# A graph network kernel: the first node groups' splits and products put among the sums of the last edge pairs

### Which function is being tuned?

```python
h = relu(layernorm(x))                                   # 1250 nodes x 512
e = concat([h[src], h[dst], edge_attr])                  # 20000 edges, sorted by dst
m = mish(mish(e @ W1 + b1) @ W2 + b2)
agg = segment_sum(m, dst)
u = mish(concat([h, agg]) @ W3 + b3)
x1 = x + layernorm(h + u @ W4 + b4) * gamma + beta
h2 = relu(layernorm(x1))
mean = segment_sum(h2[src], dst) / max(deg, 1)
out = x1 + layernorm(h2 @ Ws + mean @ Wn + bias) * gamma1 + beta1
```

### What was edited?

In the sorted arm, pairs 77 and 78 and the first two node groups are interleaved on VectorE and TensorE. VectorE splits the aggregate of group 0 once pair 75 is added, and of group 1 once pair 77 is added; Ws and Wn are split and the u of group 0 is made before pair 78 is added. TensorE makes the z3 product of group 0 ahead of the sums of pair 77, and that of group 1 ahead of the sums of pair 78. ScalarE's second mish of pair 77 waits for the addition of pair 75 and no longer for the z2 of pair 78. The loads of node rows and three vectors wait for the last z1, the stores of the adjacency for its last addition, and GpSimd's additions of b4 and beta0 only for those loads. A fourth condition on the first window of the last four pairs (it has to lie in the last group) chooses the arm. So that the buffers don't overlap, their addresses are moved, and the low part of the adjacency in the other arm has one buffer for two. The diff leaves out the addresses, semaphore names and the ends of both arms.

```diff
--- before
+++ after
+LAST_PAIRS = 4
...
+            last_group = float((NG - 1) * GW)
+            dve.tensor_scalar(flags[:, 3 * BLOCKS - 1 - APART:], base_b[0:1, PAIRS - LAST_PAIRS:PAIRS - LAST_PAIRS + 1],
+                              last_group, None, ALU.is_lt).then_inc(s_ix, 1)
...
-            sp.wait_ge(s_edge_done, 1)
-            sp.wait_ge(s_pe_edge, 1)
+            sp.wait_ge(s_pre1, PAIRS)
...
-            for k in ("b4", "beta0", "gamma0", "bias1"):
+            for k in ("b4", "beta0", "gamma0"):
                 sp.dma_start(vec[k][:], v[k].partition_broadcast(P)).then_inc(s_vec, 16)
+            sp.wait_ge(s_adj_done, 1)
             for n in range(NT):
                 sp.dma_start(adj_d[n].rearrange("p (a e) -> p a e", a=NT),
                              adjT[:, :, n * P:(n + 1) * P]).then_inc(s_adjst, 16)
+            sp.wait_ge(s_edge_done, 1)
+            sp.dma_start(vec["bias1"][:], v["bias1"].partition_broadcast(P)).then_inc(s_bias, 16)
...
-            pool.wait_ge(s_edge_done, 1)
...
-            act.wait_ge(s_pre2, 2 * PAIRS)
+            act.wait_ge(s_read, 1)
             step(mm, 2, first=False)
-            act.wait_ge(s_read, 1)
+            act.wait_ge(s_read, 2)
             step(mm, 3, first=False)
...
                 step(mm, 3, ea=False)
-                step(mm, 4, ea=False, last=True)
                 if sorted_tiles:
+                    dve.wait_ge(s_adj, PAIRS)
+                    dve.sem_inc(s_adj_done, 1)
+                    add(mm, 1)
+                    dve.wait_ge(s_agg, PAIRS - 3)
+                    dve.sem_inc(s_read, 1)
+                    h1_low(mm, 4)
+                    cap2(mm, 3)
+                    hots(mm, 3)
+
+                    dve.wait_ge(s_h1s, PAIRS)
+                    agg_high(0)
+                    agg_low(0)
+                    z2_bias(mm, 4)
                     add(mm, 2)
-                dve.sem_inc(s_read, 1)
-                cap2(mm, 4)
-                if sorted_tiles:
+                    dve.wait_ge(s_agg, PAIRS - 2)
+                    dve.sem_inc(s_read, 1)
+                    tail2(mm, 3)
+                    cap2(mm, 4)
                     hots(mm, 4)
-                tail2(mm, 4)
-                for c in (3, 4):
-                    if sorted_tiles:
-                        add(mm, c)
-                    else:
+                    add(mm, 3)
+                    dve.wait_ge(s_msg, 2 * PAIRS - 2)
+                    z3_in(0)
+                    dve.wait_ge(s_agg, PAIRS - 1)
+                    agg_high(1)
+                    agg_low(1)
+                    dve.wait_ge(s_pre2, 2 * PAIRS)
+                    split_w(6)
+                    low_w(6)
+                    tail2(mm, 4)
+                    split_w(7)
+                    u_out(0)
+                    u_low(0)
+                    low_w(7)
+                    add(mm, 4)
+                    dve.wait_ge(s_agg, PAIRS)
+                    dve.sem_inc(s_edge_done, 1)
+                else:
+                    dve.sem_inc(s_read, 1)
+                    step(mm, 4, ea=False, last=True)
+                    dve.sem_inc(s_read, 1)
+                    cap2(mm, 4)
+                    tail2(mm, 4)
+                    for c in (3, 4):
                         every_window(mm, c)
-                dve.wait_ge(s_agg, PAIRS if sorted_tiles else ET * NT + 1)
+                    dve.wait_ge(s_agg, ET * NT + 1)
...
-            def nodes2_all():
+            def first_groups():
+                dve.wait_ge(s_pre2, 2 * PAIRS)
                 agg_high(0)
                 agg_low(0)
-                split_w(6)
-                low_w(6)
-                split_w(7)
                 z3_in(0)
                 agg_high(1)
                 agg_low(1)
-                low_w(7)
+                split_w(6)
+                low_w(6)
                 u_out(0)
                 u_low(0)
+                split_w(7)
+                low_w(7)
+
+            def nodes2_all():
                 one_ahead_static(nodes2)
...
                 add_up(mm, 0)
-                add_up(mm, 1)
-                add_up(mm, 2)
+                if sorted_tiles:
+                    pe.wait_ge(s_h1, 2 * PAIRS)
+                    z3_product(0)
+                    add_up(mm, 1)
+                    nodes2_all(lambda: add_up(mm, 2))
+                else:
+                    add_up(mm, 1)
+                    add_up(mm, 2)
 
...
+            def nodes2_all(last_sums):
+
+                def nodes2(g, ahead, behind):
+                    if ahead:
+                        z3_product(g + 1)
+                    if behind:
+                        h2_turned(g - 1)
+                    else:
+                        last_sums()
+                    pe.wait_ge(s_us, g + 1)
+                    split_done(pe, "W4")
+                    for j in range(2):
+                        since(pe, s_y, 2 * g)
+                        square(psum[:, 2 + j, :], u_hi, u_lo, "W4", j * P).then_inc(s_o4, 1)
+                    if behind:
+                        y_product(g - 1)
+                        q_product(g - 1)
+
                 one_ahead_static(nodes2)
                 h2_turned(NG - 1)
```

More of the change, by code:

```diff
@@ L132, in build @@
         max_row = sb("max_row", [1, BLOCKS], I32)
-        flags = sb("flags", [1, 3 * BLOCKS - 1 - APART])
+        flags = sb("flags", [1, 3 * BLOCKS - APART])
         span_max = sb("span_max", [1, 1], I32)
@@ L157, in build @@
         top[0] = phase
+        r2 = [sb("r20", [P, 2, D])]
+        zb = [sb("zb0", [P, 2, D])]
+        onehot = [sb(f"onehot{j}", [P, P]) for j in range(4)]
         r1_at = top[0]
         r1 = sb("r1", [P, 2, D])
-        r2 = [sb(f"r2{q}", [P, 2, D]) for q in range(2)]
-        zb = [sb(f"zb{q}", [P, 2, D]) for q in range(2)]
+        r2.append(sb("r21", [P, 2, D]))
+        zb.append(sb("zb1", [P, 2, D]))
         h1f_at = top[0]
         h1f = sb("h1f", [P, 2, D])
-        onehot = [sb(f"onehot{j}", [P, P]) for j in range(4)]
         adj_at = top[0]
@@ L172, in build @@
                                          offset=w3a_lo_at + q * C * GW * 4) for q in range(2)]
+        b2b = sb("b2b", [P, 2, D])
         ea_st = [sb(f"ea_st{q}", [P, GW], F32R) for q in range(2)]
@@ L177, in build @@
         idx_ab = [sb(f"idx_ab{h}", [P, 2, 4], I32) for h in range(2)]
-        b2b = sb("b2b", [P, 2, D])
         top[0] = phase
+        x1t = [sb(f"x1t{k}", [P, D]) for k in range(4)]
+        vec = {"bias1": sb("vec_bias1", [P, D])}
+        assert top[0] == r1_at
         g_hi = sb("g_hi", [P, C, GW], F32R)
+        r3 = sb("r3", [P, 2, D])
+        z3 = sb("z3", [P, 2, D])
+        assert top[0] == h1f_at
         g_lo = sb("g_lo", [P, C, GW], F32R)
[L184 to L190, removed]
+        assert top[0] == adj_at
         y_lo = sb("y_lo", [P, NT, D], F32R)
@@ L193, in build @@
         assert top[0] == adj_at + NT * NP * 2
-        xt.append(sb("xt1", [P, D]))
+        u_at = top[0]
+        u_lo = sb("u_lo", [P, C, GW], F32R)
+        u_hi = sb("u_hi", [P, C, GW], F32R)
+        xt = [sb(f"xt{j}", [P, D]) for j in range(2)]
         ht = [sb(f"ht{j}", [P, D]) for j in range(2)]
-        x1t = [sb(f"x1t{k}", [P, D]) for k in range(4)]
-        vec = {k: sb(f"vec_{k}", [P, D]) for k in ("b4", "beta0", "gamma0", "bias1")}
+        vec.update({k: sb(f"vec_{k}", [P, D]) for k in ("b4", "beta0", "gamma0")})
         h2o = [nc.alloc_sbuf_tensor_at(f"h2o{j}", [P, D], F32, offset=w1c_at + j * D * 4) for j in range(2)]
@@ L203, in build @@
         rs2 = sb("rs2", [P, 2, 4])
-        top[0] = phase
+        top[0] = r1_at
         adj_f = [sb(f"adj_f{b}", [P, NP], F32R) for b in range(2)]
         vec.update({k: sb(f"vec_{k}", [P, D]) for k in ("gamma1", "beta1")})
-        adj_l = [sb(f"adj_l{b}", [P, NP], F32R) for b in range(2)]
         assert top[0] <= adj_at
+        adj_l = nc.alloc_sbuf_tensor_at("adj_l", [P, NP], F32R, offset=u_at)
         src_f = nc.alloc_sbuf_tensor_at("src_f", [P, 4 * QUADS], F32, offset=r1_at)
@@ L234, in build @@
         s_vec = sem("vectors_in")
+        s_bias = sem("bias1_in")
         s_vec4 = sem("last_vectors_in")
@@ L299, in build @@
         s_agg = sem("segment_added")
-        s_read = sem("last_but_two_messages_read")
+        s_read = sem("late_messages_read")
         s_edge_done = sem("agg_complete")
-        s_pe_edge = sem("pe_edges_done")
+        s_adj_done = sem("adjacency_complete")
         s_ghi = sem("agg_hi")
@@ L625, in rows @@
                     pool.tensor_tensor(xt[j][:], xt[j][:], vec["beta0"][:], ALU.add).then_inc(s_xb, 1)
-            pool.wait_ge(s_vec, 64)
+            pool.wait_ge(s_vec, 48)
             for g in range(NG):
@@ L925, in _ @@
             dve.tensor_tensor(flags[:, BLOCKS:2 * BLOCKS - 1], later, earlier, ALU.is_lt).then_inc(s_ix, 1)
-            dve.tensor_tensor(flags[:, 2 * BLOCKS - 1:], near, top_row, ALU.is_le).then_inc(s_ix, 1)
```

(39 more changed lines are left out.)

### What did one profiled run look like?

The page is one execution under the profiler, slowest core; times in us unless marked ns, Lnnn a source line. Parts: engine busy times, 40 slices in busy tenths (PEclk is TensorE's granted clock), DMA queues, the critical chain, the costliest instruction groups (busy, mean ns, idle before and its releaser), DMA issues. The chain is left out here.

```text
span 1090.8 us, 19153 instructions
## 1 busy us (share of the span) xinstructions
PE 1030.1 (94%) x6042; PEld 901.4 (83%) x6042; DVE 905.5 (83%) x1648; ACT 735.6 (67%) x818; POOL 527.9 (48%) x396
## 2 busy tenths in 40 slices
PE   4999699999999999999999999999999957999997
PEld 4779588888888888888888888888888757887785
DVE  5445499999999999999999999999999758777355
ACT  1321388888888888888888888888888724452221
POOL 0304766666666666566666666666665111411110
PEclk9999899999999999999999999999999968999998
DMA  8463566666666666676666666666667144311043
GB/s 273 159 217 106 116 140 132 134 137 128 131 131 133 132 131 130 134 135 129 131 131 133 129 130 133 136 133 130 129 132 186 22 127 105 107 59 45 26 138 103
DMA packets 83551, 138.92 MB, mean 127 GB/s; under 512 B 25074, under 2 KB 36034, under 8 KB 83522
## 3 DMA queue, kind: packets, MB, share of 16 engines
q0 software_dynamic: 35392, 88.04, 39.9%
q1 hardware_dynamic: 48130, 50.51, 15.2%
HBM read 122.84 MB, written 15.66 MB: 127 GB/s over the span
## 5 line engine op out<-in xcount | busy, mean ns | idle before, releaser
L573 POOL DMA_INDIRECT ga<-tab_b,idx_ab x158 | 258.1, 1634 | 163.9 <-DMA ga<-tab_a,idx_ab 135.9
L562 POOL DMA_INDIRECT ga<-tab_a,idx_ab x158 | 206.5, 1307 | 122.9 <-PE psum L1454 71.9
L1471 PE MATMUL psum<-w_hi,h_hi 128*128 128x512 f32 x632 | 254.8, 403 | 0.0
L1471 PE MATMUL psum<-w_lo,h_hi 128*128 128x512 f32 x632 | 247.9, 392 | 0.0
L1492 PEld LDWEIGHTS psum<-onehot,r 128*128 128x128 f32 x1264 | 156.2, 195 | 13.8 <-DVE r L999 5.0
L1492 PE MATMUL psum<-onehot,r 128*128 128x48 f32 x1264 | 151.9, 274 | 7.2 <-DVE aggT L1030 7.2
L1476 PE MATMUL psum<-w_hi,h_lo 128*128 128x512 f32 x632 | 156.1, 389 | 0.0
L693 ACT ACTIVATE r<-psum 128x1024 f32<-128x1024 f32 x79 | 81.2, 1028 | 106.5 <-PE psum L1454 106.5
L1476 PEld LDWEIGHTS psum<-w_hi,h_lo 128*128 128x128 f32 x632 | 118.6, 188 | 24.6
L1471 PEld LDWEIGHTS psum<-w_hi,h_hi 128*128 128x128 f32 x632 | 119.2, 189 | 23.7 <-DVE h_hi L976 0.2
L1471 PEld LDWEIGHTS psum<-w_lo,h_hi 128*128 128x128 f32 x632 | 119.2, 189 | 23.6
(11 more groups left out here) (138 smaller groups left out, 2024.0 us busy)
## 6 DMA issues: line engine op xcount, KB each, us to landing
ea_raw<-ea_t SPq DMA_DIRECT2D x158, 64.0 KB, 3.0
adj_d<-adjT SPq DMA_DIRECT2D x10, 320.0 KB, 5.3
adj_in<-adj_d SPq DMA_DIRECT2D x10, 320.0 KB, 3.5
xin<-x SPq DMA_DIRECT2D x10, 256.0 KB, 5.6
tab_h<-hout SPq DMA_DIRECT2D x10, 256.0 KB, 5.4
tab_a<-a_sb SPq DMA_DIRECT2D x10, 256.0 KB, 4.2
tab_b<-b_sb SPq DMA_DIRECT2D x10, 256.0 KB, 3.3
xt<-x SPq DMA_DIRECT2D x10, 256.0 KB, 3.3
```

The costliest lines, as they stand in the source:

```text
L562: pool.indirect_dma_start(out=ga[q][:, j, :], out_offset=None, in_=tab_a, in_offset=bass.IndirectOffsetOnAxis(ap=idx_ab[c // 2 % 2][:, q, ...
L573: pool.indirect_dma_start(out=ga[q][:, j, 0:D], out_offset=None, in_=tab_b, in_offset=bass.IndirectOffsetOnAxis(ap=idx_ab[c // 2 % 2][:, q ...
L1471: pe.matmul(o, h1_hi[q][:, k, j * P:(j + 1) * P], part[slot][:, k, :], start=k + i == 0, stop=False)
```

### How fast was the old version?

| what | value |
|---|---|
| the profiled execution's own time | 1092.71 us |
| its span | 1090.8 us |
| mean granted TensorE clock | 0.975 |
| TensorE matmul busy | 1030.1 us (94%) |
| VectorE busy | 905.5 us (83%) |
| ScalarE busy | 735.6 us (67%) |
| GpSimd busy | 527.9 us (48%) |

### What happened to the run time?

Change in run time: -1.0%.

| kernel | median us | lowest to highest | span profiled | mean granted clock |
|---|---|---|---|---|
| before | 1089.82 | 1089.41 to 1094.34 (4 runs) | 1090.8 | 0.975 |
| after | 1078.49 | 1077.76 to 1080.49 (4 runs) | 1077.1 | 0.982 |

The ratio is 0.9897, with a 95% interval of 0.9879 to 0.9914: the kernel became 11.3 us faster. The two spans differ by more, 13.7 us, because the profiled run of before was itself 2.9 us above its median. It reached the sums of pair 75 at 860.64 us, the run of after at 857.69 us. Of the change only the comparison that chooses the arm and the loads of node rows and vectors (issued from 852.45 us on) come earlier, and the start of these sums varies by itself: in a run of the kernel before with fillers, further down, it came at 858.39 us.

The account below looks back on a forecast made before the run. Before, engines waiting by turns bound the stretch; after, VectorE should. Of VectorE's idle time 18.2 - 6 = 12 us go and the clock costs 1: 1089.8 - 12 + 1, about 1078.8 us, range 1074 to 1084.5.

Parts of the forecast that it names:

- about 18.2 us of VectorE's idle time: VectorE before group 1's z3 read: 14.8 us idle from 870 to 910 us, plus 3.40 us just before 869.44.
- 6 us left: VectorE still waits 5 us for group 0's z3 product and pair 77's sums, and 1 us for u_hi.
- ScalarE's earlier start: ScalarE begins pair 77's mish before the last z2, recovering most of VectorE's 3.40 us wait.
- GpSimd's additions: Busy 4.22 + 2.61 us beside VectorE before; now beside the last messages, counted as moved.
- the clock cost 1 us: If the clock still falls, group 1's product and W4's come later, costing 0 to 4 us; 1 taken.
- group 1's product at 5.4 us of full clock: TensorE's z3 product of group 1: 8.8 us at a clock of about 0.62, so some 5.4 us at full clock.
- the gain to last to the end: Behind the stretch the same order of work begins earlier, so the gain stays, ending at about 1078.8 us.
- strongest way to the other side: Clock at 0.5 throughout, messages slowed by row loads and adjacency stores: gain used up, about 1092 us; slower given 0.03.
- The sum: Whole kernel: 1089.8 - 12 + 1, about 1078.8 us, from idle time removed and clock cost.

Follow-up runs that it names:

- the first four experiments: Changed kernel with old engine order, late loads, ScalarE's pair 77 mish held, or group 1's split and product late: 1090.35, 1082.39, 1080.58, 1087.02 us.

### Why was the prediction right?

The measured outcome, 11.3 us faster (1089.82 to 1078.49 us, ratio 0.9897), has one main cause: VectorE's waits between the last edge pairs and the first node groups were filled with work that used to stand behind them. Between the sums of pair 75 and the read of group 1's z3, VectorE's idle time fell from 18.50 to 7.55 us while its busy time stayed at 31 us. The runs show it: with the old order on VectorE, TensorE and ScalarE and only the early loads, stores and GpSimd additions kept, the kernel took 1090.35 us, so no gain; with group 1's split and product alone put back behind pair 78's sums it took 1087.02 us, and that stretch grew by 8.6 us of the 11.6 it had lost, some 2.4 of them because that product then ran at a mean granted clock of 0.70 (8.15 us for 5.75).

The gain has two parts, which two more kernels tell apart. Matmuls that nothing reads ("fillers"), put into TensorE's idle stretches of the kernel before, held the granted clock at 1.00 (0.72 without) and made the stretch 43.82 us for 49.59; in the changed kernel they held it at 0.97 (0.87 without), with both z3 products at full clock, and made the stretch 37.05 for 38.03. So with the clock held in both, the order alone is worth 43.82 - 37.05 = 6.8 us, or some 7.4 us without the 0.6 us by which the fillers themselves delayed group 0's product in the changed kernel. The other 5.8 - 1.0 = 4.8 us are for the most part time that TensorE lost at 1.2 GHz while VectorE waited for it (4.0 us of waits), and that now mostly passes under VectorE's own work; 0.8 us are VectorE's busy time, 31.09 us in the kernel before and 30.30 with the fillers. Each figure is the difference of two traces. The Trainium skill, "TensorE: Matmul & The Clock Gate", section "What's actually happening", says that the array runs at 1.2 or 2.4 GHz according to how busy it has been; by that rule, the trace agrees: in the kernel before with fillers, where TensorE was idle for at most 0.40 us at a time up to the end of group 1's product, the clock stayed up, and in the kernel before, behind idle times of 2.44 and 2.43 us around the sums of pair 76, it fell: the sums of pair 77 took 3.62 us for 1.88.

The steps of the prediction, one by one:

- It took about 18.2 us of VectorE's idle time as what could go, with 6 us left: 5 us behind group 0's product and pair 77's sums, and 1 us for u_hi. Counted from pair 75's sums, VectorE was idle 18.50 us in the kernel before and 7.55 us in the changed one, of which 5.72 and 1.12 us are these two waits. This step held, 1.6 us of idle time more being left than it said.
- It expected ScalarE's earlier start to recover most of a 3.40 us wait. The wait is gone. With ScalarE's second mish of pair 77 alone held again until pair 78's z2, a wait of 4.66 us came back, but VectorE's busy time fell by 2.05 us, since less of it lay beside GpSimd's additions; so the stretch grew by 2.45 us and the kernel took 1080.58 us. The earlier start is worth 2.45 us, which is most of 3.40.
- It counted GpSimd's additions as moved, not removed. VectorE's operations beside them were stretched by 0.81 + 1.07 + 0.95 + 1.08 = 3.9 us in the kernel before and by 0.61 + 1.08 + 2.10 = 3.8 us after: held. The Trainium skill, "SBUF — State Buffer", section "SBUF: two separate sides", says that VectorE and GpSimd share one port pair, and that the one that starts first keeps it for its whole instruction where VectorE works in a mode with two ports or reads two inputs from SBUF; the trace agrees in that the upper limit on 128x1024 numbers took 1.77 us for 0.69 beside GpSimd's additions, and the split `h_lo`, which reads two inputs, 1.83 for 1.22.
- It let the clock cost 1 us, by way of the z3 product of group 1 and the products with W4 behind it. The size was nearly right and the place wrong: this is the step that failed. Group 1's product did run partly at 1.2 GHz (7.9 us for 5.8), but VectorE had other work meanwhile, apart from 1.12 us in which it waited for ScalarE, and it cost nothing: with that product at full clock the part behind the stretch took 181.35 us for 181.38. The cost stood in group 0's product, 7.3 us for the 5.75 us it took at full clock with the fillers, because VectorE waited for it: 1.6 us.
- It priced group 1's product at 5.4 us of full clock; at full clock it takes 5.75 to 5.83 us. The 5.4 came from a mean clock of ten microseconds, which was not that of the product alone. The difference of 0.4 us is small beside the range given.
- It expected the gain to last to the end. From the read of group 1's z3 on, the changed kernel takes 181.38 us for 180.57. These 0.8 us are no clear loss: in the five other runs with the early loads or with the fillers this part took 180.05 to 181.79 us. The gain lasted.
- It said nothing of what the early loads are for. With the loads and GpSimd's additions again behind pair 78, VectorE waited 6.54 us for the first rows, the part behind the stretch grew by 6.0 us, and the kernel took 1082.39 us. Early, they stretch VectorE's work by 3.7 us (30.48 for 26.78) and make the stretch 4.5 us longer, which is most of what they save.
- Its strongest way to the other side was a clock of 0.5 throughout, with the row loads and adjacency stores slowing the last messages. It did not come about: the stretch ran at a mean granted clock of 0.87, and VectorE reached pair 78's addition at 895.14 us without a wait.

The sum came out at 1078.8 us for 1078.49 us measured. That closeness is partly luck. By the two traces 10.95 us of idle time and 0.6 us of busy time went, less 0.8 us behind, which makes 10.75 us; the sum had 12 - 1. The medians give 11.3 us, and 12.2 us if the kernel before is taken at the 1090.65 us that it showed beside the first four experiments.

### What carries over to other kernels?

Where engines take turns, count the idle time of the engine that does a part of every turn, and ask which later work is already free to run; what stays is what that engine must still wait for, and it can be named line by line in advance. An operation that runs at a lowered clock costs only where somebody waits for it: move it under other work, and its slowness is paid for. Loads moved ahead to serve the moved work were needed here, but the additions of a second engine that come with them may slow the first; price them where they land.

### What did the runs show of the hardware?

- The granted clock fell after short idle times. In the changed kernel TensorE idled 0.74 us, worked for 3.9 us, idled 2.21 us and began group 0's product at full clock; from 871.5 to 874.7 us its matmuls of 256 columns came by 0.21 us for 0.12. With ScalarE's second mish of pair 77 held until pair 78's z2, eight matmuls of 512 columns behind an idle time of 1.79 us took 3.48 us, where they take 2.0 us in the kernel before.
- The idle time alone does not settle it. The same eight matmuls behind the same 1.79 us took 2.11 us in the changed kernel with fillers, all of which come behind these matmuls, and 2.52 us behind 1.77 us in the kernel with group 1's split and product late.
- Filling worked: with 9, 9, 16, 11 and 25 matmuls of 512 columns in its gaps, TensorE kept a granted clock of 1.00 through the whole stretch, and the kernel before became 4.9 us faster (1090.54 to 1085.60 us) by work whose result is thrown away.
- GpSimd's additions lengthen even VectorE's smallest operations: two one-hot comparisons of 48 columns took 2.50 us beside them for 0.40 us in the changed kernel, and 1.42 us in the same kernel with fillers.
